# A graph layer on one NeuronCore: node scores split 416 to 364 between TensorE and VectorE, sums of squares per block on ScalarE, mask block in the drain, and another order in the dense pass

### What does this kernel compute?

```python
def _L0_gnn_ref(x, edge_attr, W1, W2, att_l, att_r, bias, ln_gamma, ln_beta, src, dst):
    N = x.shape[0]                                  # 100000 nodes, 64 features, 50000 edges
    x_t = x @ W2.T
    ar = (x * att_r).sum(-1)                        # one score for each node
    er = ar[dst]
    f_srt = jnp.concatenate([x[src], edge_attr], axis=-1) @ W1.T
    el = (f_srt * att_l).sum(-1)
    e = jax.nn.leaky_relu(er + el, 0.01)
    e_max = jax.ops.segment_max(e, dst, num_segments=N)
    ex = jnp.exp(e - e_max[dst])
    denom = jax.ops.segment_sum(ex, dst, num_segments=N)
    alpha = ex / denom[dst]
    h = jax.ops.segment_sum(x_t[src] * alpha[:, None], dst, num_segments=N)
    out = h + bias
    mu = out.mean(-1, keepdims=True)
    var = ((out - mu) ** 2).mean(-1, keepdims=True)
    return (out - mu) * jax.lax.rsqrt(var + 1e-5) * ln_gamma + ln_beta

def reference(x, src, dst, edge_attr_16, ...):      # src, dst sorted by dst
    return _layernorm(x + _L0_gnn_ref(x, edge_attr_16, ..., src, dst), axis=-1)
```

### What does the change do?

- TensorE scores 416 of the 780 columns (26 tiles of 16) and VectorE 364 (14 tiles of 26). The smaller buffers lie 23 ring places higher, so `XPS` goes from 117 to 140 and `EMS` from 46 to 69; the windows among the gathers move (`AT`), and the copy of the edge features in DRAM is issued later.
- ScalarE squares each block by itself with a sum output, in place of one square for a group and VectorE's reduction; the root follows on the same engine.
- The block of VectorE that makes the masks and quad indices for the dense pass (14 instructions, `none` to `s_quad`) moves from ahead of the score rounds to the drain, behind the last join (`s_fin`) and ahead of the wait for `s_fsq`. The code between is unchanged apart from `spreads`.
- Dense pass: the tile of extra nodes is the last instead of the fourth, `AHEAD` is 3, `root` and `factors` stand at other places, four buffers `fin` instead of two, and of the two last big tiles 36 of 52 columns are scaled by VectorE (`scaled`).

```diff
@@ -40,17 +40,23 @@
     SIZES = (20, 32) + (TN,) * 13 + (28, 24)
     assert sum(SIZES) == TW
     TL = [(P, sum(SIZES[:i]), n) for i, n in enumerate(SIZES)]
-    TL.insert(3, (XP, TW, 4))
-    NT, AHEAD = len(TL), 4
+    TL.append((XP, TW, 4))
+    NT, AHEAD = len(TL), 3
+
+    ROWS_V = {NT - 3: 16, NT - 2: 0}
+
+    ROOTS = {i: [(max(TL[i][2] - 18, TL[i][2] // 2), i + 1)] for i in range(AHEAD, NT - 4)}
+    ROOTS[NT - 4] = [(18, NT - 3), (40, NT - 2)]
+    ROOTS[NT - 3] = [(0, NT - 1)]
 
     def windows_of(b, n):
         return sum(16 * (TL[i][2] // 4) for i in range(b, n, 3))
 
-    XN, XTILES = 25, 12
-    TX, TXTILES = 24, 20
+    XN, XTILES = 26, 14
+    TX, TXTILES = 16, 26
     XC0 = XN * XTILES
     assert XC0 + TX * TXTILES == TW
-    X_ENDS, X_PAIR, X_CAT, X_LAST, X_NODE, X_MASK = 8, 3, 4, 2, 10, 2
+    X_ENDS, X_PAIR, X_CAT, X_LAST, X_NODE = 8, 3, 4, 1, 10
     TXC = TX // 8
     NXC = TXC * TXTILES
 
...
@@ -200,7 +206,7 @@
 
 
 
-        EMS, XPS = 46, 117
+        EMS, XPS = 69, 140
         em32 = [flat[0:EP, EMS * E1 + b * EW:EMS * E1 + (b + 1) * EW].bitcast(i32) for b in range(EBITS)]
         xp = [flat[:, XPS * E1 + b * TX * D:XPS * E1 + (b + 1) * TX * D] for b in range(3)]
         XT = XPS * E1 + 3 * TX * D
@@ -219,7 +225,8 @@
 
         def by_node(i, np_, nj):
             return bn[i % BN][0:np_, 0:nj // 2, :].rearrange("p q (h w) -> p (q h) w", h=2)
-        fin = [arx[:, b * 7 * TN:(b + 1) * 7 * TN].rearrange("p (k n) -> p k n", n=TN) for b in range(2)]
+        FN = 4
+        fin = [arx[:, b * 3 * TN:(b + 1) * 3 * TN].rearrange("p (k n) -> p k n", n=TN) for b in range(FN)]
 
         psA = ctx.enter_context(nc.psum_tensor("psA", [P, 2, 512], f32))
         psG = [ctx.enter_context(nc.psum_tensor(f"psG{b}", [P, 2, 512], f32)) for b in range(2)]
@@ -363,7 +370,6 @@
         s_ft = sem("s_ft")
         s_mm2 = sem("s_mm2")
         s_sq = sem("s_sq")
-        s_var = sem("s_var")
         s_dev = sem("s_dev")
         s_u = sem("s_u")
         s_g = sem("s_g")
...
@@ -471,8 +478,6 @@
             for h in range(2):
                 with nc.allow_non_contiguous_dma(reason="one number for each partition"):
                     sp.dma_start(att2[h * D:(h + 1) * D, h:h + 1], att_r.unsqueeze(1)).then_inc(s_att, 16)
-            sp.dma_start(attr_rows[0:EDGES, :].rearrange("(p n) f -> p (n f)", p=125),
-                         edge_attr.rearrange("(p n) f -> p (n f)", p=125)).then_inc(s_attr, 16)
 
             with unsorted(sp):
                 def halves(to, a):
@@ -495,14 +500,10 @@
                     sp.wait_ge(s_rowu, k)
                     chunk(k)
                 sp.wait_ge(s_rsc, 16 * SC_)
-                sp.wait_ge(s_attr, 16)
                 edges(dsti[:, 1:EW + 1], ranked[:, 1], s_again)
                 neighbours(ranked[:, 1:2], s_again)
                 edges(srci[:, 0:EW], ranked[:, 0], s_again)
-                with nc.allow_non_contiguous_dma(reason="parts of records"):
-                    sp.dma_start(attr_rows[0:EDGES, :].bitcast(i32).rearrange("(p n) f -> p n f", p=125),
-                                 ranked[:, 2:WORDS].rearrange("(p n) f -> p n f", p=125)).then_inc(s_again, 16)
-                sp.wait_ge(s_again, 16 * 11)
+                sp.wait_ge(s_again, 16 * 10)
 
             def early(b):
                 sp.dma_start(xe[b % 3], x[0:P * TW, :].rearrange("(p n) f -> p n f", p=P)[:, b * XN:(b + 1) * XN, :]
...
@@ -540,6 +541,17 @@
             sp.dma_start(attr_rows[EDGES:EP * EW, :].rearrange("(p n) f -> p (n f)", p=2),
                          pairwin[0:2, 0:(EP * EW - EDGES) // 2 * DE]).then_inc(s_zero, 16)
 
+
+            sp.dma_start(attr_rows[0:EDGES, :].rearrange("(p n) f -> p (n f)", p=125),
+                         edge_attr.rearrange("(p n) f -> p (n f)", p=125)).then_inc(s_attr, 16)
+
+            with unsorted(sp):
+                sp.wait_ge(s_attr, 16)
+                with nc.allow_non_contiguous_dma(reason="parts of records"):
+                    sp.dma_start(attr_rows[0:EDGES, :].bitcast(i32).rearrange("(p n) f -> p n f", p=125),
+                                 ranked[:, 2:WORDS].rearrange("(p n) f -> p n f", p=125)).then_inc(s_again, 16)
+                sp.wait_ge(s_again, 16 * 11)
+
             for b in range(3, XTILES):
                 sp.wait_ge(s_xeu, b - 2)
                 early(b)
...
@@ -586,7 +598,9 @@
                 if i + 3 < NT:
                     sp.wait_ge(s_sel, i + 1)
                     x_rows(i + 3)
-                sp.wait_ge(s_y, i + 1)
+                sp.wait_ge(s_y, sum(ROWS_V.get(t, 1) > 0 for t in range(i + 1)))
+                if i in ROWS_V:
+                    sp.wait_ge(s_yv, sorted(ROWS_V).index(i) + 1)
                 if i >= WS:
                     sp.wait_ge(s_st[i % WS], 16 * (i // WS))
                 sp.dma_start(node_rows(out, i), part(wt[i % WR], i)).then_inc(s_st[i % WS], 16)
@@ -663,7 +677,7 @@
                 pool.wait_ge(s_rar, 16)
                 window(er0[:, 0:EW + 1], rank_ar[:, :], smi[0:EP, 0:1], s_ewin)
 
-            AT = {32: end_windows, 50: rank_rows, 57: node_windows, 64: halo_windows, 121: ar_windows, 133: edge_windows}
+            AT = {31: end_windows, 46: rank_rows, 54: node_windows, 62: halo_windows, 126: ar_windows, 137: edge_windows}
             assert max(AT) < ZONE
 
             pool.wait_ge(s_srcb, 1)
...
@@ -769,7 +782,7 @@
             for i, b in enumerate(range(NBITS - 1, -1, -1)):
                 act.wait_ge(s_nm, i + 1)
                 A.copy(nmask[b], (nm0, nm1)[i % 2].bitcast(i32)).then_inc(s_nmc, 1)
-                transposed(X_MASK)
+                transposed(1 + i % 2)
             act.wait_ge(s_ns, 1)
             act.dma_start(node_slot.rearrange("(p n) w -> p (n w)", p=P), nu).then_inc(s_nsw, 16)
             act.wait_ge(s_nsw, 16)
@@ -819,24 +832,27 @@
                 g, banks, j = gview(n)
                 act.wait_ge(s_mm2, units_in(n)[-1] + 1)
                 if n >= 2:
-                    act.wait_ge(s_var, n - 1)
-                A.activation(sqr[n % 2][:, 0:banks, 0:j, :], g[:, :, :, D:G], ACT.Square).then_inc(s_sq, 1)
+                    act.wait_ge(s_g, n - 1)
+                for b in range(banks):
+                    for i in range(j):
+                        ins = A.activation(sqr[n % 2][:, b, i, :], g[:, b, i, D:G], ACT.Square,
+                                           accum_out=st[n % 2][:, 0, b * j + i:b * j + i + 1])
+                ins.then_inc(s_sq, 1)
 
             def roots(n):
                 w = gview(n)[1] * gview(n)[2]
-                act.wait_ge(s_var, n + 1)
+                act.wait_ge(s_sq, n + 1)
                 deviation(st[n % 2][:, 0, 0:w], st[n % 2][:, 0, 0:w], tiny_bias).then_inc(s_dev, 1)
 
             for n in range(NG + 2):
                 for r in ROUNDS_AT.get(n, ()):
                     weights(r)
-                if 0 <= n - 2 < NG:
-                    roots(n - 2)
                 if n < NG:
                     for u in units_in(n):
                         out_of_blocks(u)
                 if 0 <= n - 1 < NG:
                     squares(n - 1)
+                    roots(n - 1)
 
 
             act.wait_ge(s_cx, 1)
@@ -859,15 +875,15 @@
             def root(i):
                 np_, off, nj = TL[i]
                 act.wait_ge(s_bn, i + 1)
-                deviation(fin[i % 2][0:np_, 0, 0:nj], by_node(i, np_, nj)[:, :, 2], eps[0:np_, :]).then_inc(s_sd, 1)
+                deviation(fin[i % FN][0:np_, 0, 0:nj], by_node(i, np_, nj)[:, :, 2], eps[0:np_, :]).then_inc(s_sd, 1)
 
             def apply(i, j0, j1):
                 np_, off, nj = TL[i]
                 act.wait_ge(s_rb, i + 1)
                 for j in range(j0, j1):
                     ins = A.activation(wt[i % WR][0:np_, j, :], wt[i % WR][0:np_, j, :], ACT.Identity,
-                                       bias=fin[i % 2][0:np_, 2, j:j + 1], scale=fin[i % 2][0:np_, 1, j:j + 1])
-                if j1 == nj:
+                                       bias=fin[i % FN][0:np_, 2, j:j + 1], scale=fin[i % FN][0:np_, 1, j:j + 1])
+                if j1 == ROWS_V.get(i, nj):
                     ins.then_inc(s_y, 1)
 
             for i in range(AHEAD):
@@ -875,11 +891,14 @@
                 apply(i, 0, TL[i][2])
             root(AHEAD)
             for i in range(AHEAD, NT):
-                half = TL[i][2] // 2
-                apply(i, 0, half)
-                if i + 1 < NT:
-                    root(i + 1)
-                apply(i, half, TL[i][2])
+                j0 = 0
+                for j, r in ROOTS.get(i, ()):
+                    if j > j0:
+                        apply(i, j0, j)
+                    root(r)
+                    j0 = j
+                if j0 < ROWS_V.get(i, TL[i][2]):
+                    apply(i, j0, ROWS_V.get(i, TL[i][2]))
 
         @block.tensor
         def _(pe):
...
@@ -1168,11 +1187,10 @@
```

(52 more changed lines are left out.)

### Where does the old version spend its time?

The page is one execution under the profiler, slowest core; times in us unless marked ns, Lnnn a source line. Parts: engine busy times, 40 slices in busy tenths (PEclk is TensorE's granted clock), DMA queues, the critical chain, the costliest instruction groups (busy, mean ns, idle before and its releaser), DMA issues.

```text
span 986.6 us, 9299 instructions
## 1 busy us (share of the span) xinstructions
PE 401.5 (41%) x2364; PEld 372.2 (38%) x2364; DVE 780.1 (79%) x1683; ACT 495.4 (50%) x1345; POOL 646.7 (66%) x626
## 2 busy tenths in 40 slices
PE   1999798810666666767766763000000000000000
PEld 0978798800555565667755662000000000000000
DVE  7975969289898988988897865057399999999960
ACT  1421332200344444455454542124707999999998
POOL 4777887527777777777777700477778778778400
PEclk9995555555777777877776865555555555555555
DMA  5976348521432322323322310136583886886713
GB/s 193 359 252 238 122 139 282 140 73 39 173 67 59 73 63 64 69 61 68 66 67 61 62 37 19 29 102 220 169 301 89 291 294 241 291 284 251 239 70 139
DMA packets 88702, 144.33 MB, mean 146 GB/s; under 512 B 64220, under 2 KB 65295, under 8 KB 84706
## 3 DMA queue, kind: packets, MB, share of 16 engines
q1 hardware_dynamic: 61956, 85.44, 25.9%
q0 software_dynamic: 23088, 41.91, 15.4%
q10 hardware_dynamic: 3604, 16.38, 4.9%
HBM read 100.85 MB, written 46.03 MB: 149 GB/s over the span
## 4 chain that ended last, share of the span: by engine, by line
DVE 34%; POOL 20%; PE 19%; ACT 11%; issue 10%; DMA 5%; SPq 0%; ACTq 0%; DVEq 0%; POOLq 0%
POOL xs L637 13%; ACT xs L868 9%; PE psA L977 6%; DVE yard L1345 6%; POOL xs L683 6%; PE psG L909 5%; PE psG L988 4%; DVE prod L1189 3%; PE psA L921 3%; DVE elb L1192 3%; DVE yard L1366 2%; DVE st L1353 2%; DVE xs L1443 2%; DVE xs L1445 1%; DMA xs<-slot_rows,qidx 1%
## 5 line engine op out<-in xcount | busy, mean ns | idle before, releaser
L683 POOL DMA_INDIRECT xs<-in_x_dram,srcb x392 | 395.4, 1009 | 135.2 <-issue 125.6
L868 ACT ACTIVATE xs<-xs,arx 128x64 f32<-128x64 f32 (+1 forms) x784 | 262.6, 426 | 23.4 <-DVE arx L1459 23.4
L637 POOL DMA_INDIRECT xs<-slot_rows,qidx x196 | 225.2, 1149 | 64.6 <-issue 59.1
L977 PE MATMUL psA<-yard,xs 128*65 128x128 f32 x784 | 126.3, 320 | 26.8 <-DVE yard L1345 25.7
L977 PEld LDWEIGHTS psA<-yard,xs 128*65 128x65 f32 x784 | 108.6, 165 | 35.0 <-DVE yard L1345 31.7
L988 PE MATMUL psG<-w,yard 65*128 65x129 f32 x784 | 113.5, 301 | 0.0
L909 PEld LDWEIGHTS psG<-att,xs 128*128 128x128 f32 x480 | 108.0, 329 | 9.8 <-ACT xs L735 9.8
L1345 DVE TENSOR_SCALAR yard<-iota,lrb,wb 128x128 f32<-128x128 f32 x392 | 107.5, 364 | 0.5
L988 PEld LDWEIGHTS psG<-w,yard 65*128 65x128 f32 x784 | 107.5, 217 | 0.8
L909 PE MATMUL psG<-att,xs 128*128 128x2 f32 x480 | 101.7, 334 | 8.5 <-ACT xs L735 8.5
L735 ACT COPY xs<-psA 128x512 f32<-128x512 f32 x60 | 34.9, 587 | 97.2 <-PE psA L921 90.3
(11 more groups left out here) (246 smaller groups left out, 591.4 us busy)
## 6 DMA issues: line engine op xcount, KB each, us to landing
home<-in_x_dram SPq DMA_DIRECT2D x13, 1664.0 KB, 11.7
out_dram<-xs SPq DMA_DIRECT2D x13, 1664.0 KB, 6.9
xs<-in_x_dram ACTq DMA_DIRECT2D x17, 768.0 KB, 4.2
slot_rows<-yard SPq DMA_DIRECT2D x64, 192.0 KB
yard<-in_x_dram SPq DMA_DIRECT2D x12, 800.0 KB, 6.9
xs<-in_x_dram,srcb POOLq DMA_INDIRECT x392, 2.5
xs<-slot_rows,qidx POOLq DMA_INDIRECT x196, 4.5
attr_rows<-in_edge_attr_dram SPq DMA_DIRECT2D x1, 3125.0 KB, 13.9
```

Source lines behind the costliest of these rows:

```text
L637: gp.indirect_dma_start(to, None, table, bass.IndirectOffsetOnAxis(ap=numbers, axis=0)).then_inc(s, 16)
L683: gp.indirect_dma_start(xs[:, g % RING, 0:D], None, x[:, :], bass.IndirectOffsetOnAxis(ap=srcb[:, g:g + 1], axis=0)).then_inc(s_gs[c % GS] ...
L868: ins = A.activation(wt[i % WR][0:np_, j, :], wt[i % WR][0:np_, j, :], ACT.Identity, bias=fin[i % 2][0:np_, 2, j:j + 1], scale=fin[i % 2][ ...
L977: ins = T.matmul(psA[0:E1, u % 2, j * BK:(j + 1) * BK], xs[:, (k * EP + b0 + j) % RING, :], hotw[u % 4][:, j, :], start=True, stop=True)
```

### How fast was the old version?

| | us |
|---|---|
| median of 3 executions (983.74 to 986.94) | 986.75 |
| the profiled execution | 988.56 |
| its span | 986.6 |
| busy: VectorE / GpSimd / ScalarE / TensorE | 780.1 / 646.7 / 495.4 / 401.5 |

### What did the forecast say?

It took TensorE's products to hold the opening, VectorE and ScalarE as co-limiters of the loop above GpSimd's gathers, and GpSimd's windows to pace the dense pass: 987 - 26 + 4.5 - 15, about 950 us, range 928 to 978.

### What happened to the run time?

The edit saved 3.3% of the run time.

The changed kernel takes 953.58 us (median of 4 executions, 951.89 to 955.65), the kernel before beside it 986.85 us: ratio 0.9669, 95% interval 0.9641 to 0.9698. The profiled execution has a span of 951.3 us against 986.6, 35.3 us less.

A forecast was written before the change was run, and what follows sets the result against it.

The forecast's parts named there:

- GpSimd's two stands vanish and the last gather starts 21 us earlier: Opening: GpSimd's stands of 6.88 and 15.60 us nearly vanish, so the last gather comes at 544 us instead of 565.
- the loop starts 17 us earlier: Opening: eight TensorE chunks of 2.45 us fall away (19.6 us) and the mask block leaves; blocks start 17 us earlier.
- the removed reduction and the earlier start bring the loop's end forward by 26 us: Block loop: 36.6 us of VectorE reductions go, ScalarE becomes co-limiter; end about 572 us, 26 gained including the opening's 17.
- six small squares take 2.0 us of ScalarE: Block loop: six squares at the dense scaling's 334 ns each take 2.0 us, a ScalarE group about 3.5 us.
- The rival (squares of 0.45 us and 1018 us in all): Block loop: sum output makes squares 450 ns, a ScalarE group 4.2 us, loop end near 640; chance of slower 0.07.
- the mask block costs 4.5 us in the drain: Drain: the mask block stands before the fix-up's reduction, which costs 4.5 us.
- in the dense pass only the tail counts, 15 us: Dense pass: GpSimd's windows pace it, so only earlier factors (7.5 us) and VectorE's 36 rows in the tail gain: 15 us.

### Why was the prediction right in the total, and where its steps missed?

The forecast was 950 us with a range of 928 to 978; the kernel takes 953.6 against 986.9 us. That the total came so near is partly luck, as sizes were wrong in opposite directions: opening and loop gave 16.7 us where 26 were expected, the dense pass 22.0 where 15 were, and the drain took 3.4 where 4.5 were.

**The main cause.** The gain has two sources of comparable size. The dense pass gives 22 us: with its old form put back alone the kernel takes 976.3 us. The new opening (the split of the node scores with its ring places and windows, which were not separated) gives about 15 us: with the old opening put back alone the kernel takes 968.6 us, as GpSimd, which must issue 392 gathers at about 1.3 us each, then stands again for 15.5 and 7.3 us. The drain gives 3.4 us back, and the reduction taken off VectorE is worth a few us at most.

**Step "GpSimd's two stands vanish and the last gather starts 21 us earlier": right in kind, too large.** They vanished (22.5 us), yet the last gather came only 13.2 us earlier (550.95 for 564.19). The sum left out that GpSimd meets other costs in their place:

```profile
57.18 2.64 POOL L651 DMA_INDIRECT xs<-end_rows,smi  x1 [3.91 <-DMA end_rows<-pairs]
...
187.05 1.71 POOL L697 DMA_INDIRECT xs<-in_x_dram,srcb  x1 [0.30 <-issue]
```

Up to the last gather the two timelines add up to this: 22.5 us of stands gone, a new stand of 3.9 us at an earlier window, 5.0 us more for the DMAs themselves (some gathers near 190 us take 1.6 to 1.7 us instead of 0.95), 2.0 us more between them, and 1.6 us less of small waits, which leaves 13.2. Why those gathers are longer stays open.

**Step "the loop starts 17 us earlier": it was 9.3.** TensorE's eight chunks came off in full: the scores left it and were stored 19.4 us earlier (175.33 for 194.75 us), and the write of the table that the window reads was issued 16.0 us earlier (195.41 for 211.39). But their window is fixed behind the 126th gather and started at 207.65 instead of 214.32. VectorE then waited 13.4 us for the second window. The step took readiness of the data for readiness of the queue. It did not matter: with both windows six gathers earlier the loop started 4.9 us earlier and yet ended 4.8 us later, with its last gather, and the kernel took 957.7 us, no less than the changed one.

**Step "the removed reduction and the earlier start bring the loop's end forward by 26 us": it was 16.7.** The prediction named the limit, that the gathers forbid an end before 555 us, but then placed the end by a mixture of engines' loads. The loop ended 31.9 us behind the last gather, with 35.3 before; in the traces of both kernels and six variants that distance is 32 to 37 us, while the last gather moves from 549 to 564 us and the start from 241 to 256. So the end of the loop follows the last gather, with a chain of rounds and groups behind it, and not the start. The 36.6 us of reductions that left VectorE were worth about 3 us: put back alone, they made 956.1 us, which is not clear of noise, and VectorE's wait of 12.4 us for gathered rows vanished. The freed time became waits: 13.6 us for gathered rows and 11 us more for ScalarE (35.3 against 24.4 with the reduction put back), which has the squares one by one now. The prediction had named both as limits. Its reading that VectorE has no gap in the loop before holds for the stretches of plain groups, one every 3.29 us, and not for the whole: over the whole loop it waited 26.6 us for ScalarE's squares. VectorE's load, ScalarE's and GpSimd's row lie so close together in this loop that freeing one only uncovers the others.

**Step "six small squares take 2.0 us of ScalarE": mis-sized, harmless.** They follow each other every 0.20 us, sum output included; the timeline of the changed kernel:

```profile
390.85 0.22 ACT L838 ACTIVATE yard<-psG 128x65 f32<-128x65 f32 x1
...
390.97 0.19 ACT L838 ACTIVATION_READ_ACCUMULATOR yard<-psG 128x1 f32 x1
391.06 0.21 ACT L838 ACTIVATE yard<-psG 128x65 f32<-128x65 f32 x1
391.17 0.19 ACT L838 ACTIVATION_READ_ACCUMULATOR yard<-psG 128x1 f32 x1
391.26 0.21 ACT L838 ACTIVATE yard<-psG 128x65 f32<-128x65 f32 x1
```

That is 1.2 us for six where the nearest row, the scaling of the dense pass at 0.334 us, had given 2.0; a group takes 2.75 us of ScalarE (root to root, 392.20 to 394.95) instead of the expected 3.5. The rival (squares of 0.45 us and 1018 us in all) fell with it. The row was a poor model most likely because the scaling takes its scale and its bias from memory; no run varied that alone. The Trainium skill, "ScalarE: Activation LUTs", "What ACT_TABLE_LOAD costs", puts about 93 ns on each such pointer operand. This trace agrees roughly: 426 ns for one scaling of 64 columns with two pointers against 220 for a square of 65, though the two also differ in function and in where they read.

**Step "the mask block costs 4.5 us in the drain": 3.4.** Product to store took 8.9 instead of 5.4 us. What the prediction did not see is that the block had left a place where it would by now have been free: put back there alone, the loop started no later, as it sat inside VectorE's wait for the window (3.16 instead of 13.44 us left); the kernel measured 951.5 us, a difference within noise, though the drain is 3.4 us shorter in its trace.

**Step "in the dense pass only the tail counts, 15 us": the tail was right (13.9), the rest was missed (8.1).** Before, VectorE stood 15.56 us at the extra tile because its factors wait for a root that ScalarE gives only after 52 rows of the tile before. The prediction wrote this gain off, since GpSimd's windows pace the stage. They do so only once VectorE has caught up with them. Before, that was, behind the stand, at the last tile of 52 alone: VectorE was ready for it at 915.17 us and waited 1.52, so both limits met there, 274.9 us behind the first window. After, VectorE catches up early, waits 0.3 to 2 us at most tiles (9.5 us together from the first tile behind its old stand on) and begins that tile at 266.8. So of the 15.56 us about half came through and half was given back in these waits. The row of windows as a whole is no shorter, 284 to 285 us to the start of the last one in both (641.80 to 925.45, 628.50 to 913.31). The last window of this tile even starts equally late behind the first one, 264 us, but it landed much sooner; before (L637) and after (L651):

```profile
905.96 4.18 POOL L637 DMA_INDIRECT xs<-slot_rows,qidx  x1 [0.30 <-issue]
...
892.52 0.95 POOL L651 DMA_INDIRECT xs<-slot_rows,qidx  x1 [0.30 <-issue]
```

Before it was one of the slow ones and landed 10.7 us after its start, at 916.69; after it was a short one and had landed when VectorE came for it at 895.29. So two limits fell, VectorE's stand and this landing, and the 8.1 us needed both; how they share it was not separated. In the tail, VectorE's share of the scaling gives 8.7 us (962.3 us with it back on ScalarE), and the earlier factors probably most of the remaining five: ScalarE got them 5.7 us behind the tile's start (901.02 - 895.29) instead of 13.3 (929.95 - 916.69); that part was not run alone.

### What carries over to other kernels?

Where one engine issues a long fixed row of DMAs, follow that row first: its stands and its last entry are what can be gained, and work taken from an engine that runs level with it uncovers the row, or the next engine, and gains little. Data that is ready sooner helps only if its window's turn in the queue comes sooner too, and a window put ahead of its data stalls everything behind it. Of a stand on an engine that is about to be overtaken by another limit, a part still counts, namely up to the point where the two meet: compute that point instead of taking all or nothing.

### What did the runs show of the hardware that was not expected?

GpSimd's indirect DMA, 0.95 us as a rule, takes 3.4 to 4.4 us once in each of 13 tiles of the dense pass, exactly where VectorE adds two operands from SBUF (1.4 and 2.1 us in the two short tiles at the start). The timeline of the changed kernel:

```profile
751.47 0.95 POOL L651 DMA_INDIRECT xs<-slot_rows,qidx  x1 [0.30 <-issue]
752.11 3.62 DVE L1455 TENSOR_TENSOR xs<-xs,home 128x3328 f32<-128x3328 f32 x1
752.72 3.83 POOL L651 DMA_INDIRECT xs<-slot_rows,qidx  x1 [0.30 <-issue]
755.77 4.40 DVE L1461 BATCH_NORM_STATS2 prod<-xs 128x6 f32<-128x128 f32 x22
756.86 0.95 POOL L651 DMA_INDIRECT xs<-slot_rows,qidx  x1 [0.30 <-issue]
```

It ends 0.8 us behind VectorE's addition, as all of them do; the masked copies with masks from PSUM and the moments before and behind leave it at 0.91 to 0.96. That is about 3 us a tile on the engine whose row of windows paces this stage; no run took it away. The Trainium skill, "SBUF — State Buffer", "Who interferes with whom", says that a VectorE instruction with two SBUF inputs contends with a GpSimd instruction that reads SBUF. This trace agrees as far as it goes: the DMA takes its index column from SBUF and took 3.83 us beside such an addition; no run changed the place of an operand.

The sum output was cheaper than expected as well: a square of 65 columns and the read of its accumulator repeat together every 0.20 us.
